# Four graph layers on one core: where the hyperbolic layer applies W and forms its denominator

## What was changed

The columns of the product are used otherwise. The new rows that HYPER multiplies hold, in columns 0 to 126, X (before W) times the factor per row, and in column 127 gamma - 1. The product with adj then gives 127 features of A @ (factor * X) and, as the 128th column, the denominator. The missing feature is minus the sum of the other 127, since X's rows sum to zero; so W is applied behind the product with its last row subtracted from every row (`w2_less`; its last row is zero, so the denominator's column doesn't enter). All weighing goes, on VectorE and TensorE, with `g_sum`, `g_whole`, `g_parts` and `pick`. HYPER's lists of whole pieces become shorter. Two things are added at the start: an eleventh constant load, W's last row spread over all partitions, and VectorE's subtraction, ahead of which VectorE waits for all constants.

```diff
-WHOLE = {..., GCN2: (4, 5, 8, 11), HYPER: tuple(range(4, 12)), NORMED: (6, 7, 8)}
-WHOLE_FIRST = {..., HYPER: tuple(range(4, 12)), NORMED: (4, 6, 9, 10)}
+WHOLE = {..., GCN2: (4, 5, 8, 11), HYPER: (4, 5, 8, 11), NORMED: (6, 7, 8)}
+WHOLE_FIRST = {..., HYPER: (5, 8), NORMED: (4, 6, 9, 10)}
+SUM_COL = D - 1
...
# ScalarE, start
+            act.dma_start(w2_last[:, :], w2[SUM_COL].partition_broadcast(P)).then_inc(consts_in, 16)
-            act.wait_ge(consts_in, 16 * 10)
+            act.wait_ge(consts_in, 16 * 11)
# ScalarE, finish of GCN2, step 13
-                        act.activation(g_high, part(g_col, place(s, p), KT), ACT.Copy)
# ScalarE, finish of HYPER, step 1
-                        act.activation(t1[:, :], e1, ACT.Copy).then_inc(flag("den_rows_up"), 1)
# VectorE, start
             dve.wait_ge(consts_up, 5)
-            TT(pick[:, :], ident[:, 0:1], ident[:, 1:2], ALU.add).then_inc(consts_up, 1)
+            dve.wait_ge(consts_in, 16 * 11)
+            TT(w2_less[:, :], w["w2"][:, :], w2_last[:, :], ALU.subtract).then_inc(consts_up, 1)
# VectorE, finish of GCN2, steps 12 and 13
-                        TS(part(g_col, place(s, p), KT), c[:, 10, :], -1.0, None, ALU.add)
-                        TT(rows(t1[:, :]), rows(e0), bc(c[:, 10, :]), ALU.mult)
+                        TS(rows(t1[:, :])[:, :, SUM_COL], c[:, 10, :], -1.0, None, ALU.add)
+                        TT(rows(t1[:, :])[:, :, 0:SUM_COL], rows(t2[:, :])[:, :, 0:SUM_COL], bc(c[:, 11, :], SUM_COL),
+                           ALU.mult)
-                        TT(g_low, part(g_col, place(s, p), KT), g_high.bitcast(F32), ALU.subtract)
# VectorE, panel
-                    if s == HYPER and q in G_DVE:
-                        weigh_piece(p, q)
# TensorE, product
-                    weigh(q, high[:, q % HI], first=q == G_PE[0])
-                    weigh(q, low[:, slot], last=q == G_PE[-1])
# TensorE, finish of HYPER, step 2
-                        turned("hyper_rows", e0, t0)
-                        pe.wait_ge(flag("g_whole_up"), 1 + p + 1)
-                        pe.wait_ge(flag("den_rows_up"), 1 + p + 1)
+                        by_tiles("hyper_rows", e0, t0, w2_less)
                         for k in range(KT):
-                            mm(acc(p, k, 1), g_whole[:, k * P:(k + 1) * P], ones[:, 0:1], start=True, stop=False)
-                            last = mm(acc(p, k, 1), t1[:, k * P:(k + 1) * P], pick[:, :], start=False, stop=True)
+                            last = mm(acc(p, k, 1), t0[:, k * P:(k + 1) * P], ident[:, SUM_COL:SUM_COL + 1],
+                                      start=True, stop=True)
```

More of the change, by code:

```diff
@@ L61 @@
 SPLIT = [m for m in range(len(SMOOTHED)) if m >= len(EARLY) and m - len(EARLY) not in WHOLE_LATE]
-WHOLE = {KNN: (4, 5, 6, 10, 11), GCN1: (), GCN2: (4, 5, 8, 11), HYPER: tuple(range(4, 12)), NORMED: (6, 7, 8)}
-WHOLE_FIRST = {KNN: (0, 1, 4, 5), GCN1: (5, 6, 7, 9), GCN2: (), HYPER: tuple(range(4, 12)), NORMED: (4, 6, 9, 10)}
+WHOLE = {KNN: (4, 5, 6, 10, 11), GCN1: (), GCN2: (4, 5, 8, 11), HYPER: (4, 5, 8, 11), NORMED: (6, 7, 8)}
+WHOLE_FIRST = {KNN: (0, 1, 4, 5), GCN1: (5, 6, 7, 9), GCN2: (), HYPER: (5, 8), NORMED: (4, 6, 9, 10)}
 def is_first(p):
@@ L93 @@
     assert [piece_at(r, t) for t in range(PER_X)] == [piece_at(r - 1, PIECES - PER_X + t) for t in range(PER_X)]
-G_DVE = WHOLE[HYPER]
-G_PE = tuple(q for q in range(PIECES) if q not in G_DVE)
+SUM_COL = D - 1
 STREAMED = range(SMOOTH, NORMED + 1)
@@ L158, in build @@
         b02_bc, _ = place("b02_bc", [D], F32)
+        w2_last, _ = place("w2_last", [D], F32)
+        w2_less, _ = place("w2_less", [D], F32)
         b_cols, _ = place("b_cols", [3], F32)
@@ L268, in end @@
                 assert self.k == self.per, (self.k, self.per)
-        def weighed(p, q):
-            return p * (len(G_DVE) * JT) + sum(r <= q for r in G_DVE) * JT
         def piece(s, p, q):
@@ L548, in finish @@
                     if q == 13:
-                        g_high = g_place(place(s, p))[:, :, 0]
                         act.wait_ge(flag("gcn2_g"), p + 1)
-                        act.activation(g_high, part(g_col, place(s, p), KT), ACT.Copy)\
-                           .then_inc(flag("gcn2_g_high"), 1)
                         act.wait_ge(flag(f"new_x{s}"), p + 1)
@@ L668, in _ @@
             dve.sem_inc(acc_free, 2)
-            for which in (xr_used, *(flag(n) for n in ("normed_acc", "g_whole_up", "hyper_den", "den_rows_up", "sums_read", "gcn1_t2"))):
+            for which in (xr_used, *(flag(n) for n in ("normed_acc", "sums_read", "gcn1_t2"))):
                 dve.sem_inc(which, 1)
@@ L708, in rest_of_x @@
                 dve.wait_ge(x_ready[s], turn + 1)
[L710 to L728, removed]
             def variances(s, p, src):
@@ L918, in finish @@
                         mob.link(TS(c[:, 10, :], c[:, 10, :], 2.0, None, ALU.mult))
-                        TS(part(g_col, place(s, p), KT), c[:, 10, :], -1.0, None, ALU.add).then_inc(flag("gcn2_g"), 1)
-                        mob.link(TT(c[:, 10, :], c[:, 10, :], c[:, 5, :], ALU.mult))
+                        TS(rows(t1[:, :])[:, :, SUM_COL], c[:, 10, :], -1.0, None, ALU.add).then_inc(flag("gcn2_g"), 1)
+                        mob.link(TT(c[:, 11, :], c[:, 10, :], c[:, 5, :], ALU.mult))
                         mob.end()
-                        TT(rows(t1[:, :]), rows(e0), bc(c[:, 10, :]), ALU.mult).then_inc(flag(f"new_x{s}"), 1)
+                        TT(rows(t1[:, :])[:, :, 0:SUM_COL], rows(t2[:, :])[:, :, 0:SUM_COL], bc(c[:, 11, :], SUM_COL),
+                           ALU.mult).then_inc(flag(f"new_x{s}"), 1)
                     if q == 13:
[L924 to L928, removed]
+                        dve.wait_ge(flag("gcn2_g"), p + 1)
                         dve.wait_ge(flag(f"new_x{s}"), p + 1)
@@ L1102, in add_turned @@
                 last.then_inc(flag(name), 1)
[L1104 to L1113, removed]
             def product(s, p, q):
@@ L1128, in product @@
                     for j in range(JT):
-                        if s == HYPER and j == JT - 1:
-                            pe.wait_ge(flag("g_sum_steps"), weighed(p, q))
                         for i in range(CH):
@@ L1281, in _ @@
                 if p == 0:
-                    pe.wait_ge(consts_in, 16 * 10)
+                    pe.wait_ge(consts_in, 16 * 11)
                     pe.wait_ge(consts_up, 6)
```

19 lines of the change are left out of this document (3 added, 16 removed).

## What the kernel has to compute

```
mx    = X @ W
XW    = tanh(|mx|/|x| * artanh(|x|)) * mx / |mx|
gamma = 2 / max(1 - |XW|^2, 1e-5)
num   = A @ (gamma * XW)            # 4096 x 128
den   = clamp(A @ (gamma - 1))      # 4096 x 1
...   = num / den, then functions of its rows' norms, a ReLU, and the next normalisation
```

## Where the time went without the edit

| | |
|---|---|
| median of 3 runs | 1846.61 us (1843.27 to 1846.63) |
| the profiled execution | 1844.16 us |
| its span, first to last instruction | 1842.3 us |
| granted TensorE clock, mean | 0.952 |
| TensorE busy | 1620.6 us, 88% |
| VectorE busy | 1360.9 us, 74% |
| ScalarE busy | 734.0 us, 40% |
| GpSimd busy | 219.1 us, 12% |
| DMA | 460.38 MB, mean 250 GB/s |

### Profiler output for the unedited kernel

The page is one execution under the profiler, slowest core; times in us unless marked ns, Lnnn a source line. Parts: engine busy times, 40 slices in busy tenths (PEclk is TensorE's granted clock), DMA queues, the critical chain, the costliest instruction groups (busy, mean ns, idle before and its releaser), DMA issues.

```text
span 1842.3 us, 18690 instructions
## 1 busy us (share of the span) xinstructions
PE 1620.6 (88%) x6268; PEld 1158.1 (63%) x6268; DVE 1360.9 (74%) x1388; ACT 734.0 (40%) x569; POOL 219.1 (12%) x222
## 2 busy tenths in 40 slices
PE   0488989898888877798888999999998999999997
PEld 0244446676666655566566888877766576577775
DVE  7867438579999997477548786788864967957776
ACT  0000035444344435243225665676533433334553
POOL 0000000000000005788750000000000000000000
PEclk9988999999998998898899999999999999999999
DMA  9967857600000017798687997999776767579993
GB/s 388 410 230 306 305 218 288 237 0 12 23 11 23 11 67 274 304 363 306 256 314 295 375 374 275 375 363 365 284 268 226 274 217 286 191 271 361 382 360 108
DMA packets 75983, 460.38 MB, mean 250 GB/s; under 512 B 10016, under 2 KB 15008, under 8 KB 25248
## 3 DMA queue, kind: packets, MB, share of 16 engines
q1 hardware_dynamic: 57024, 415.26, 59.0%
q10 hardware_dynamic: 14816, 36.12, 5.2%
q0 software_dynamic: 4096, 8.40, 1.3%
HBM read 436.67 MB, written 10.49 MB: 243 GB/s over the span
## 4 chain that ended last, share of the span: by engine, by line
PE 53%; DVE 17%; issue 10%; POOL 9%; ACT 2%; DMA 1%; DVEq 0%; POOLq 0%; ACTq 0%
PE ps L1141 18%; PE ps L1155 9%; POOL gathered L391 9%; PE ps L1132 9%; DVE top_v L1038 8%; PE ps L1174 6%; DVE top_i L1040 4%; PE ps L1112 3%; PE ps L1081 1%; PE ps L1183 1%; DMA gathered<-scaled_rows,ids 1%; PE ps L1093 1%; DVE g_sum L722 1%; PE ps L1075 1%; DVE low L695 1%
## 5 line engine op out<-in xcount | busy, mean ns | idle before, releaser
L700 DVE TENSOR_TENSOR low<-raw,high 128x2048 fp32r<-128x2048 f32 x224 | 503.7, 2289 | 147.4 <-ACT high L421 143.6
L421 ACT ACTIVATE high<-raw 128x2048 fp32r<-128x2048 f32 x224 | 420.9, 1910 | 183.8 <-PE ps L1155 119.7
L1141 PE MATMUL ps<-high,xh 128*128 128x512 f32 x960 | 314.2, 409 | 24.6 <-ACT high L421 13.7
L1141 PE MATMUL ps<-high,xl 128*128 128x512 f32 x960 | 302.0, 396 | 0.0
L1132 PE MATMUL ps<-raw,xh 128*128 128x512 f32 x640 | 282.3, 596 | 3.1 <-ACT scores L634 2.5
L1155 PE MATMUL ps<-low,xh 128*128 128x512 f32 x960 | 258.2, 391 | 1.3 <-DVE low L700 1.3
L1141 PEld LDWEIGHTS ps<-high,xh 128*128 128x128 f32 x960 | 181.5, 192 | 73.1 <-issue 23.7
L1132 PEld LDWEIGHTS ps<-raw,xh 128*128 128x128 f32 x640 | 121.7, 192 | 144.6 <-issue 138.0
L1141 PEld LDWEIGHTS ps<-high,xl 128*128 128x128 f32 x960 | 184.1, 192 | 39.4
L1155 PEld LDWEIGHTS ps<-low,xh 128*128 128x128 f32 x960 | 181.3, 189 | 40.4 <-DVE low L700 1.7
L391 POOL DMA_INDIRECT gathered<-scaled_rows,ids x128 | 180.7, 1412 | 50.1 <-issue 37.0
(11 more groups left out here) (180 smaller groups left out, 1387.7 us busy)
## 6 DMA issues: line engine op xcount, KB each, us to landing
raw<-at SPq DMA_DIRECT2D x396, 1024.0 KB, 5.3
xh<-t ACTq DMA_DIRECT2D x24, 512.0 KB, 3.9
xr<-x_in ACTq DMA_DIRECT2D x12, 512.0 KB, 5.8
x_after<-t ACTq DMA_DIRECT2D x12, 512.0 KB, 6.2
xr<-x_after ACTq DMA_DIRECT2D x12, 512.0 KB, 6.6
scaled_rows<-t ACTq DMA_DIRECT2D x4, 512.0 KB, 3.3
gathered<-scaled_rows,ids POOLq DMA_INDIRECT x128, 5.4
out<-t ACTq DMA_DIRECT2D x4, 512.0 KB, 6.1
```

Source lines behind the costliest of these rows:

```text
L421: act.activation(high[:, q % HI], raw[:, slot_of(s, q)], ACT.Copy).then_inc(hi_ready, 1)
L700: TT(low[:, slot], raw[:, slot], high[:, q % HI].bitcast(F32), ALU.subtract).then_inc(lo_ready, 1)
L1141: mm(acc(p, i * BANK, BANK), x_part[:, at_tile + j, :], chunk(high[:, q % HI, j], i), start=(q, j) == (0, 0) and x_part is xh[b], stop=False)
```

## Expected

TensorE's own work was taken to bound HYPER's looped panels. The terms -56.9 - 17.0 - 0.8 + 16.1 = -58.6 took the profiled 1844.16 to 1785.6 us; adding 2.45 for the median gave 1788, range 1768 to 1808.

## Measured

The kernel now needs 3.5% less time.

The changed kernel takes 1780.87 us (median of 4 runs, 1774.93 to 1786.0), the kernel before 1845.36 (4 runs, 1843.27 to 1846.63): the ratio is 0.965, interval [0.961, 0.9691]. The forecast was 1788, the range 1768 to 1808. The profiled execution took 1785.34, its span 1783.5 us, so the span is 58.8 us shorter than before; the sum had 58.6. That closeness is partly luck: stage by stage, two terms missed and two places moved that the sum left alone.

A forecast was written before the change was run, and what follows sets the result against it.

The forecast's parts named there:

- Looped panels: HYPER's three looped panels: 52.0 us each, 156 against 212.85 in all, -56.9 us (bounds -48 and -63).
- Rival 2: HYPER's looped panels: the chain on VectorE and ScalarE becomes the bound, 56 to 58 us a panel, 1800 to 1806; chance 0.17.
- First panel: HYPER's first panel: piece 12 waits 7 us for the block of x; 57.8 against 74.75 us, -17.0.
- Start: VectorE's first instruction waits for all constants, landing at 28.2 us; panel 0's sums end at 65.3 instead of 49.16, +16.1.
- rival 1: Start of the kernel: the wait is absorbed and costs nothing, 1772 us; chance 0.07.
- Next stage: The stage after HYPER, where its last panel is finished: 4.36 us becomes 3.55, -0.8.
- Stage before: The stage ahead of HYPER: changed last steps are hidden by TensorE, 0, at most 1 us either way.
- Rival 3: HYPER's looped panels: stalls at piece 12 lower the clock; 1932 us if whole panels ran at that level; chance 0.03.
- rival 4: HYPER's looped panels: reduced-W product or denominator wait keeps its old length, 3 to 4 us a panel return, 1800; chance 0.03.

The follow-up runs named there:

- the two timed comparisons: Kernel before plus only the new start: 1857.41 us against 1842.02; changed kernel with wait and subtraction moved behind KNN: 1764.49 us against 1780.79.
- the kernel whose raw loads go on: Changed kernel with VectorE's wait for constants and subtraction for the reduced W moved behind the KNN stage: 1764.49 us, ratio 0.9574.
- the combined kernel: Changed kernel with late subtraction, held raw loads, and piece 12's cast and subtraction ahead of step 11 in HYPER's looped panels: 1753.39 us, ratio 0.9521.

## Review

### Why the prediction came out as it did, step by step

- *Looped panels* (52.0 forecast, 52.13 measured). The bound, the chain and the wait were as told: the denominator's reader at 9.28 us into the panel (9.0 plus its hand-off), L950's end at 37.9 (38), the cast's wait 1.29 us (1.3), VectorE busy 43.4 us (44), ScalarE 32.2 (34). Two small terms missed and offset each other: TensorE's own work is 50.6 us by the window, not 50.0, and the wait for the subtraction 0.19 us, not 0.7. Rival 2 did not come: only 0.2 us a panel are released by VectorE.
- *First panel* (57.8 forecast, 57.61 measured). The new rows end at 37.7 us into the panel (37.5); the move then needs 6.1 us to release piece 12, not the 7.1 carried over from before; what follows takes 13.8, not 13.2. The wait is 5.96 us, where 7 was forecast.
- *Start* (+16.1 forecast; +14.3 in the profile, 15.4 and 16.3 in the two timed comparisons). Direction and full pass-through held, and rival 1 fell. The term that was too large in the profile is the landing of the constants: 26.1 us, not 28.2. The sentence from the Trainium skill (DMA: Bandwidth & Descriptors, Queues, rings and completion order), that engines take turns between queues and so the rest comes quickly once raw loads stop, gave 26.5, and the trace agrees: the last constant lands 0.5 us after the time at which the eighth raw piece was taken up before, with one load more than before, and 5.2 us sooner than in the kernel whose raw loads go on.
- *Next stage* (-0.8 forecast, +2.9 measured). This step failed. The forecast took the shorter denominator, 4.36 to 3.55 us, as gain and stopped there. The scaled rows do end sooner, 34.0 us into the panel instead of 35.1, but what releases piece 12 is the move behind them, and that took 9.8 us instead of 7.4, beside raw loads. Piece 12 came 1.2 us later, after a wait of 4.53 us instead of 0.85, and the matmuls behind it ran at the lower clock level, 1.05 us a pair for 0.62. With the raw loads held back the wait is gone. In the traces that leave the loads as the change has them it is 2.03 to 4.80 us, in the two with the old hyperbolic stage 0.85 and 1.61; why the move beside raw loads takes longer than before, when raw loads ran beside it too, is not shown. The fault was to price TensorE's own work in this stage and nothing of the move that releases piece 12, although for the first panel the prediction had counted such a move, with 7.1 us.
- *Stage before* (0 forecast): GCN1 and GCN2 together +0.7 us, inside the 1 us allowed.
- *Not in the sum*: KNN -5.0 us, which came with the removal of GpSimd's memset, by what way is open. The diff removed an instruction of GpSimd and the prediction priced it at nothing without saying so. SUMS and SMOOTH +2.5 us: this stretch differs from execution to execution of one program (324.3 and 322.5 in two of the changed kernel, 321.8 before; 317.6 to 325.1 over all thirteen traces of this case), and its cause is open.
- *From the profile to the median.* The prediction added 2.45 us, by which the profiled execution before lay under the median of its runs. After, the profiled execution lies 4.5 us above. The forecast of that execution was 1785.6 and it took 1785.34; the median is 7 us below the forecast.
- *Rival 3*, the clock, has no part in the looped panels (1.00 granted). Its argument against, that the stage before has stalls as short, was not in the rows: the earlier trace rows shows TensorE busy for all of that panel's 50.00 us. So what a stall of 1.3 us does to the clock was learnt only here; *rival 4* fell with the windows above.

### What to carry to other kernels

A wait for constants is cheap or dear by where it stands: the same wait and subtraction cost 16 us as a queue's first instructions and nothing that shows behind a stage that outlasts the loads, so put one-off preparation behind the first work that needs no constants. When work is taken away from the bounding engine, follow each transfer that releases it and ask what traffic runs beside it; here the waits of two first panels shrank only when the raw loads were held back. And where two engines prepare the same piece, change the order on both: on one alone the wait only moves a row further.

### What the hardware showed that was not expected

- Ahead of piece 12 of the two first panels a move of 512 KB landed in 3.2 and 4.0 us with raw loads held back and in 5.9 to 10.0 us beside them. Raw loads alone don't set the figure: in the changed kernel's GCN1 three such moves, also beside raw loads, landed in 3.2 to 4.6 us.
- The first pair of matmuls behind a wait doesn't tell what the wait cost in clock. Ahead of piece 12 of HYPER's first panel, 4.04 us of idle (loads held) left the first pair at 0.70 us, but the next three pairs at 0.90, 1.05 and 1.06; 4.12 us (the combined kernel) left the first pair at 1.19 and the next three at 1.05. To the end of the panel the granted clock was 0.86 in the one and 0.78 in the other. In NORMED it was the same: 2.03 us (ScalarE's order changed) left the first pair at 1.12, 3.24 us (the memset put back) left it at 0.70 and the next three at 1.01 to 1.06. The clock fell to the lower of its two levels (1.2 GHz, the higher is 2.4) after each of these waits, sooner or later by a pair.
- One GpSimd instruction ahead of a loop moved a wait of 3.2 to 3.4 us in and out of it. A memset that was long done went with gathers whose mean was 31 to 39 ns above the changed kernel's 1380, 5 us of the stage in all.
